# Node stage of a relational attention layer: four stages in a row against one pipeline over windows

## The chip, the cores and the metric

The kernel runs on one core of a Trainium2 chip. The metric is the device time of one execution, in microseconds; lower is better. The core's engines are TensorE (PE, with its weight loads shown apart as PEld), VectorE (DVE), ScalarE (ACT), GpSimd (POOL) and SyncE (SP, which here only issues DMAs). Each has its own instruction stream, and they meet through semaphores. Matrix products go to PSUM, which has 8 banks of 512 fp32 columns.

## The reference, cut to what matters

Four graph layers run one after another on 3125 nodes of width 128 and 50000 edges. The change touches the last one (a heterogeneous graph transformer, HGT) and, by two lines, the two graph attention layers ahead of it (GAT, layers 1 and 2). What the last layer computes:

```python
h = relu(layernorm(x))
def _decomp(x, nt, w_comp, w_basis):      # 4 bases, 8 node types
    W = (w_comp @ w_basis).reshape(T, 128, 128)
    return einsum('ni,tio->tno', x, W)[nt, arange(n)]
k, q, v = _decomp(h, node_type, ...) for each       # (n, 8 heads, 16)
kt = einsum('nhi,thij->tnhj', k, relation_att)[edge_type, src]
e = (q[dst] * kt).sum(-1) * relation_pri[edge_type] * 16 ** -0.5
a = segment_softmax(e, dst)
vt = einsum('nhi,thij->tnhj', v, relation_msg)[edge_type, src]
agg = segment_sum(a[..., None] * vt, dst)
x = x + relu(_decomp(agg, node_type, ...) + h @ loop_weight + bias)
```

The node stage is all that comes ahead of the edges: for each node its query row q, and for each node and each of 8 edge types a row of 256 numbers, kt and vt, in a table in HBM (25600 rows). The edges then gather from that table.

## The kernel before

Nodes lie in 25 windows of 128 (`WINDOWS`), a window's nodes on the 128 partitions. All of it is fp32, except the query rows, which are split in three bf16 parts (`dst_part`) for the products with one-hot matrices later. The code is written engine by engine in blocks (`nc.Block()`). Within a block each engine runs its own list, in the order written; between two blocks all engines meet. Nothing reorders the instructions.

`layer3` before, one block after another:

1. `normalise` (L389): nine VectorE instructions over all nodes (`layernorm`, L374), with one square root on ScalarE.
2. `transpose_windows` (L403): h is transposed into `h_t`, 25 products with the identity on TensorE (L414), copied by ScalarE (L422).
3. The load block: VectorE clears the two matrices `blocks_att` and `blocks_msg` (128 x 8 types x 128, block diagonal, 8 heads of 16), then SyncE issues 29 DMAs, VectorE waits for all of them (L1943), turns node types into a column per window with one TensorE product (L1934), works out `coef` (for each node its 4 base coefficients for k, v, q and the output) in `node_coefficients` (L1821, three instructions per type), and scales `blocks_att` by `relation_pri` (L1951).
4. `typed_projections` (L1833): per window three products of `h_t` with the four bases of k, v and q (128 x 512 each, L1850); VectorE adds up the four bases with the coefficients, 12 instructions per window (L1862 the first, L1865 the others), base by base and within a base over k, v, q.
5. `transpose_windows` twice, for keys and values (`k_t`, `v_t`).
6. The tables: per window four products of 128 rows with 512 columns (L1974: two for four types each of keys, two of values), copied to `ring` (two windows deep) by ScalarE (keys, L1985) and VectorE (values, L1997) and stored by SyncE, 1 MB per window (L2010). VectorE splits the query rows every third window (`split_three`, L444).

Then `attention_hgt` begins with a spill of x and h_t (L1137).

The GAT layers gather a row of 132 numbers per edge with GpSimd (L985), 128 edges in an instruction, four in a group, 104 groups in five chunks of 26, 26, 24, 18 and 10 groups, into a ring of `GAT_RING` groups. A group's place may be written again once the group was summed (`f.staged`, by L913). VectorE begins a chunk when all its rows have landed (L1055).

Of the kernel before, what the change touches and what calls it, by code (L numbers as in the profile page):

```python
# [23 lines left out]
F32 = mybir.dt.float32  # L24
# [6 lines left out]
P = 128  # L31
N_NODES = 3125
N_EDGES = 50000
D = 128
# [33 lines left out]
GAT_RING = 36  # L68
# [893 lines left out]
def attention_gat(nc, c, table, parts, weighted, make_hots):  # L962


    with ExitStack() as st:
# [28 lines left out]
        def _(sp):  # L994
            if make_hots:
# [24 lines left out]
        def _(dve):  # L1020
            chain = Chain(dve, vec_done)
            chain(nc.vector.memset(c.acc[:], 0.0))
            for k in range(N_CHUNKS + 1):
# [48 lines left out]
        def _(pe):  # L1072
            for k in range(N_CHUNKS + 1):
# [711 lines left out]
def layer2(nc, c, a):  # L1785
    with ExitStack() as st:
# [6 lines left out]
        c.acc = sb("acc", [P, WINDOWS, D + 2 * H4])  # L1793
        gat_node_phase(nc, c, a["L2_gnn_W"], True, a["L2_gnn_a_src"].rearrange("o h k -> (o h k)"),
                       a["L2_gnn_a_dst"].rearrange("o h k -> (o h k)"), rows, a_dst, parts)
        attention_gat(nc, c, c.gat_table, parts, weighted=True, make_hots=False)
# [24 lines left out]
def node_coefficients(nc, c, chain, comp, mask, product, to):  # L1821

    shape = [P, WINDOWS, 4, BASES]
    for ty in range(TYPES):
        chain(nc.vector.tensor_single_scalar(mask[:], c.node_type[:], float(ty), ALU.is_equal))
        term = to if ty == 0 else product
        chain(nc.vector.tensor_tensor(term[:], mask[:].unsqueeze(2).unsqueeze(3).to_broadcast(shape),
                                      comp[:, :, ty, :].unsqueeze(1).to_broadcast(shape), ALU.mult))
        if ty:
            chain(nc.vector.tensor_tensor(to[:], to[:], product[:], ALU.add))  # L1830
# [37 lines left out]

def layer3(nc, c, a):
    with ExitStack() as st:  # L1870
# [3 lines left out]
        coef = sb("coef", [P, WINDOWS, 4, BASES])  # L1874
        loop_w = sb("loop_w", [D, D])
        bias = sb("bias", [P, D])
        c.node_type = sb("node_type", [P, WINDOWS])
        c.h_t = sb("h_t", [D, N_PAD])
        normalise(nc, c)
        with ExitStack() as inner:  # L1880
# [3 lines left out]
            with ExitStack() as pre:  # L1884
# [4 lines left out]
                keys, values = sbp("keys", [P, WINDOWS, D]), sbp("values", [P, WINDOWS, D])  # L1889
                k_t, v_t = sbp("k_t", [D, N_PAD]), sbp("v_t", [D, N_PAD])  # L1890
                transpose_windows(nc, c, c.h, c.h_t)
                with ExitStack() as load:
                    def sbl(name, shape, dt=F32):
                        return load.enter_context(nc.sbuf_tensor(unique(c, name), shape, dt))
                    type_i = sbl("type_i", [WINDOWS, P], I32)
# [5 lines left out]
                    with semaphore(nc, c, "cleared") as cleared, semaphore(nc, c, "loaded") as loaded, \  # L1901
# [35 lines left out]
                        def _(dve):  # L1937
                            nc.vector.memset(type_i[:], 0).then_inc(cleared, 1)
                            for t in blocks:
                                nc.vector.memset(t[:], 0.0).then_inc(cleared, 1)  # L1940
# [196 lines left out]
```

## Time and profile before

| | us |
|---|---|
| median of 3 runs (lowest, highest) | 3597.74 (3596.80, 3599.88) |
| the profiled execution | 3596.86 |
| its span, first to last instruction | 3595.1 |
| of it: first transposes of the last layer to the spill ahead of its attention (L414 to L1137) | 2669.92 to 2895.47, that is 225.55 |
| mean granted TensorE clock | 0.699 of 2.4 GHz |

Around the span lie 1.76 us. Views used: busy time of each engine by stretch, the timeline (start, length, engine, line, operation, and in brackets how long the engine had been idle and what released it), groups of instructions by line, and the waits. A product of fp32 operands shows as two records on PE and two on PEld; `xN` in a timeline row counts records.

### The profile page before, as it was taken

The numbers are of one execution on the slowest core, as the hardware profiler recorded it, in microseconds if no ns is written. First come the engines' busy times: TensorE is split into PE (matmuls) and PEld (weight loads), VectorE is DVE, ScalarE is ACT, GpSimd is POOL, SyncE is SP. The second block draws the span as 40 slices with busy tenths as digits, with TensorE's granted clock in tenths as the row PEclk, the third lists the DMA queues.
The fourth block names the chain that finished last, engine by engine and source line by source line (L and its number), as shares of the span: only waits on it lengthen the run. The fifth ranks groups of instructions, "written<-read, shape, count | busy, mean of one in ns | idle before, by whom it ended". The sixth has DMA issues, their size and how long they took to land. (4 is left out here: it accounts for less than half of the span.)

```text
span 3595.1 us, 60713 instructions
## 1 busy us (share of the span) xinstructions
PE 2274.0 (63%) x17813; PEld 1976.9 (55%) x17814; DVE 2135.7 (59%) x5167; ACT 312.7 (9%) x738; POOL 1658.9 (46%) x1674
## 2 busy tenths in 40 slices
PE   3399999957999724358475244265427932655664
PEld 2399999957999623257464233154323422554442
DVE  5588888885333371347577504255559533777876
ACT  0111111101000110000000100000000311111101
POOL 0177777710000007777770077777600057777710
PEclk9699999975555655555555656576668955777887
DMA  1266666622222105456451134355410554655640
GB/s 31 92 192 186 185 186 185 187 70 68 78 76 76 61 7 149 105 153 183 133 160 58 29 105 122 98 163 137 123 34 1 228 199 132 191 176 172 195 141 18
DMA packets 268484, 439.14 MB, mean 122 GB/s; under 512 B 50325, under 2 KB 156547, under 8 KB 264611
## 3 DMA queue, kind: packets, MB, share of 16 engines
q1 hardware_dynamic: 201762, 271.75, 23.8%
q0 software_dynamic: 66560, 165.39, 18.4%
q8 instruction: 83, 1.36, 0.1%
q14 instruction: 79, 0.64, 0.1%
HBM read 329.19 MB, written 107.76 MB: 122 GB/s over the span
## 5 line engine op out<-in xcount | busy, mean ns | idle before, releaser
L985 POOL DMA_INDIRECT rows<-gat_table,idx_src x832 | 814.4, 979 | 516.0 <-POOLq L1671 263.1
L695 POOL DMA_INDIRECT rows<-rel_src_table,idx x416 | 435.2, 1046 | 298.3 <-DVE idx L1308 152.8
L935 DVE TENSOR_TENSOR acc<-acc,psum 128x136 f32 (+1 forms) x1248 | 370.7, 297 | 170.7 <-DVE acc L935 43.4
L913 PE MATMUL psum<-rows,wide_a 128*128 128x136 f32 x1664 | 360.5, 382 | 53.1 <-issue 27.5
L1131 POOL DMA_INDIRECT x_nodes<-typed_table,idx_typed x212 | 203.2, 959 | 375.2 <-DMA h_t_spill<-h_t 310.9
L913 PEld LDWEIGHTS psum<-rows,wide_a 128*128 128x128 f32 x1664 | 312.6, 272 | 65.0 <-issue 36.4
L671 PE MATMUL psum<-weighted,onehot 128*128 128x128 f32 x832 | 322.2, 491 | 0.3 <-DVE weighted L633 0.3
L1086 PE MATMUL psum<-dst_parts,onehot_t 128*128 x2496 | 256.2, 178 | 48.3 <-DVE onehot_t L707 19.8
L808 PE MATMUL psum<-ident,h_nodes 128*104 128x128 f32 (+3 forms) x80 | 20.4, 424 | 413.1 <-DVE h_nodes L1062 396.8
L1086 PEld LDWEIGHTS psum<-dst_parts,onehot_t 128*128 128x128 bf16 x2496 | 215.4, 104 | 102.8 <-issue 55.3
L571 DVE TENSOR_TENSOR onehot<-iota,dst_local 128x512 bf16<-128x512 f32 (+1 forms) x209 | 144.0, 689 | 210.4 <-PE psum L673 210.0
L1055 DVE TENSOR_TENSOR h_nodes<-rows,psum 128x160 f32<-128x160 f32 (+5 forms) x14 | 7.7, 574 | 425.4 <-DMA rows<-gat_table,idx_src 425.4
L1586 POOL TENSOR_TENSOR x_nodes<-x_nodes,h_nodes 128x3200 f32<-128x3200 f32 x1 | 6.9, 6940 | 515.4 <-SPq L1579 515.4
L808 PEld LDWEIGHTS psum<-ident,h_nodes 128*104 128x104 f32 (+3 forms) x80 | 12.8, 180 | 417.6 <-DVE h_nodes L1062 399.1
L913 PE MATMUL psum<-values,wide_a 128*128 128x144 f32 x832 | 162.3, 342 | 111.8 <-DVE values L922 75.2
L1131 POOL DMA_INDIRECT h_t<-typed_table,idx_typed x204 | 197.8, 970 | 66.7 <-issue 60.5
L671 PEld LDWEIGHTS psum<-weighted,onehot 128*128 128x128 f32 x832 | 227.2, 333 | 1.2 <-issue 1.2
L673 PEld LDWEIGHTS psum<-weighted,onehot 128*128 128x128 f32 x832 | 227.3, 333 | 0.0
L1210 PE MATMUL psum<-dst_part,onehot_t 128*128 x1248 | 159.1, 255 | 101.8 <-DVE wide_a L1162 85.2
L1386 PE MATMUL psum<-rel_hot_t,z_part 100*128 100x128 bf16 x2496 | 209.0, 219 | 0.0
L913 PEld LDWEIGHTS psum<-values,wide_a 128*128 128x128 f32 x832 | 132.4, 220 | 134.7 <-issue 126.0
L1210 PEld LDWEIGHTS psum<-dst_part,onehot_t 128*128 128x128 bf16 x1248 | 123.1, 109 | 134.1 <-issue 109.0
(380 smaller groups left out, 4298.2 us busy)
## 6 DMA issues: line engine op xcount, KB each, us to landing
wide_a<-hot_rows SPq DMA_DIRECT2D x208, 256.0 KB
stash<-values SPq DMA_DIRECT2D x104, 256.0 KB
values<-stash SPq DMA_DIRECT2D x104, 256.0 KB, 2.6
hot_rows<-wide_a SPq DMA_DIRECT2D x104, 256.0 KB
onehot_t<-hot_t_rows SPq DMA_DIRECT2D x208, 128.0 KB, 3.1
typed_table<-ring SPq DMA_DIRECT2D x25, 1024.0 KB, 3.9
edge_row<-dst_rows SPq DMA_DIRECT2D x106, 128.0 KB
edge_row<-relation_rows SPq DMA_DIRECT2D x106, 128.0 KB
```

What stands on the lines that cost most here:

```text
L571: return nc.vector.tensor_tensor(onehot[:, g], c.iota[:, 0:P].unsqueeze(1).to_broadcast([P, GROUP, P]), c.dst_pad[:, bass.ds(q * GROUP, GR ...
L671: nc.tensor.matmul(value_sums[:, js[u], :], onehot[:, g, u, :], weighted[:, g, u, 0:D], start=False, stop=False)
L673: last = nc.tensor.matmul(share_sums[:, js[u], :], onehot[:, g, u, :], weighted[:, g, u, D:width], start=False, stop=False)
L695: nc.gpsimd.indirect_dma_start(out=rows[:, g, u, :], out_offset=None, in_=table[:, :], in_offset=bass.IndirectOffsetOnAxis(ap=idx[:, g * G ...
L808: last = nc.tensor.transpose(turned_bank(f, h, n), f.logits[:, h, 0:n], c.ident[:])
L913: last = nc.tensor.matmul(f.stages[n % len(f.stages)][:, (u % 2) * f.width:(u % 2 + 1) * f.width], f.onehot[:, q % HOT_RING, u, :], f.valu ...
L935: nc.vector.tensor_tensor(c.acc[:, windows[u], :], c.acc[:, windows[u], :], f.stages[n % len(f.stages)][:, (u % 2) * f.width:(u % 2 + 1) * ...
L985: nc.gpsimd.indirect_dma_start(out=rows[:, q % GAT_RING, u, 0:GAT_ROW], out_offset=None, in_=table[:, :], in_offset=bass.IndirectOffsetOnA ...
L1086: last = nc.tensor.matmul(dst_banks[k % 2][:, at:at + H4], in_bank(f.onehot_t[:, q % ROW_RING], u, P), parts[:, windows[u], part * H4:(par ...
L1131: nc.gpsimd.indirect_dma_start(out=landing[q % LANDING][:, u, :], out_offset=None, in_=table[:, :], in_offset=bass.IndirectOffsetOnAxis(ap ...
L1210: last = nc.tensor.matmul(in_bank(query_banks[q % 2], u, D), in_bank(f.onehot_t[:, q % ROW_RING], u, P), parts[part][:, windows[u], :], st ...
L1386: nc.tensor.matmul(pre, z_parts[k][:, b, 0:D], in_bank(rel_hot_t[:, g, b], u, P), start=False, stop=False)
```

## The change

Three parts, all in the diff below.

**The coefficients move into layer 2.** `types_state`, `types_sync`, `types_tensor` and `types_vector` are new; `layer2` makes the state and hands it to `attention_gat`, which runs each part at the head of its engine's list: SyncE issues the six loads (node types and coefficients) ahead of the first one-hot loads, TensorE transposes the types ahead of its first product, VectorE works out `c.coef` after clearing `acc`. The buffers stay allocated in layer 2, and `GAT_RING` goes from 36 to 34 in both GAT layers.

**The loads of the last layer run in the block of its layer norm.** GpSimd clears `blocks`, SyncE issues 23 DMAs (7, then after the clears 16), and VectorE waits for them behind the layer norm. `blocks_att` is scaled by one instruction in place of eight.

**Stages 4 to 6 become `typed_tables`.** One block, one pipeline over the windows. In round w TensorE makes the three products of window w, transposes keys and values of window w-1, and makes the typed rows of window w-2 by eight products: four blocks of 32 rows (two heads), each with 256 columns (8 types x 32), for keys and then for values. Block r goes to PSUM bank 4+r. ScalarE takes the first base's term (L1997 of the new file), the first two bf16 parts, the copy of the transposes, and three of the four banks of typed rows; VectorE adds the other three bases, subtracts for the parts, and copies the fourth bank. `kvq`, `kv_t`, `rest` and `ring` have two places, the three base banks and the four typed banks one.

```diff
-GAT_RING = 36
+GAT_RING = 34
...
-        attention_gat(nc, c, c.gat_table, parts, weighted=True, make_hots=False)
+        attention_gat(nc, c, c.gat_table, parts, weighted=True, make_hots=False, types=types)
...
+def types_vector(nc, c, t, dve, chain, bank):
+    nc.vector.memset(t.type_i[:], 0).then_inc(t.cleared, 1)
+    dve.wait_ge(t.loaded, 16 * 6)
+    nc.vector.tensor_copy(t.type_row[:], t.type_i[:]).then_inc(t.ready, 1)
+    dve.wait_ge(t.turned, 1)
+    chain(nc.vector.tensor_copy(c.node_type[:], bank[:, 0:WINDOWS]))
...
+def typed_tables(nc, c, basis, blocks, parts):
...
+        base_banks, turn_bank, typed_banks = c.banks[0:3], c.banks[3], c.banks[4:8]
+        by_act = (0, 1, 2)
...
+            for w in range(WINDOWS + 2):            # tensor
+                if w < WINDOWS:
+                    for m in range(3):
+                        if w:
+                            pe.wait_ge(summed, terms_done(w - 1, m))
+                        nc.tensor.matmul(base_banks[m], c.h_t[:, w * P:(w + 1) * P], basis[m][:].rearrange("i b o -> i (b o)"),
+                                         start=True, stop=True).then_inc(projected, 1)
+                if 1 <= w <= WINDOWS:
+                    v = w - 1
+                    pe.wait_ge(summed, terms_done(v, 1))
+                    if v:
+                        pe.wait_ge(kv_t_ready, v)
+                    for m in range(2):
+                        last = nc.tensor.transpose(in_bank(turn_bank, m, D), kvq[:, v % 2, m, :], c.ident[:])
...
+                if w >= 2:
+                    v = w - 2
+                    pe.wait_ge(kv_t_ready, v + 1)
+                    if v:
+                        pe.wait_ge(copied_act, v * len(by_act))
+                        pe.wait_ge(copied_dve, v * (tiles - len(by_act)))
+                    for m in range(2):
+                        for r in range(tiles):
+                            rows = slice(r * heads_tile, (r + 1) * heads_tile)
+                            last = nc.tensor.matmul(typed_banks[r][:, m * TYPES * heads_tile:(m + 1) * TYPES * heads_tile],
+                                                    kv_t[rows, v % 2, m * D:(m + 1) * D],
+                                                    blocks[m][rows, :, rows], start=True, stop=True)
...
+                    for m in range(3):              # scalar, w < WINDOWS
+                        act.wait_ge(projected, 3 * w + m + 1)
+                        if w >= 2:
+                            act.wait_ge(turned, w - 1)
+                            act.wait_ge(rest_ready, w - 1)
+                        nc.scalar.activation(kvq[:, w % 2, m, :], in_bank(base_banks[m], 0, D), ACT.Copy,
+                                             scale=c.coef[:, w, m, 0:1]).then_inc(first_term, 1)
...
+                    for m in range(3):              # vector, w < WINDOWS
+                        for b in range(1, BASES):
+                            if b == 1:
+                                dve.wait_ge(first_term, 3 * w + m + 1)
+                            else:
+                                dve.wait_ge(summed, terms_done(w, m - 1) + b - 1)
+                            nc.vector.scalar_tensor_tensor(kvq[:, w % 2, m, :], in_bank(base_banks[m], b, D), c.coef[:, w, m, b:b + 1],
+                                                           kvq[:, w % 2, m, :], ALU.mult, ALU.add).then_inc(summed, 1)
...
-                typed_projections(nc, c, basis, coef, [(0, keys), (1, values), (2, c.h)])
-                transpose_windows(nc, c, keys, k_t)
-                transpose_windows(nc, c, values, v_t)
+                typed_tables(nc, c, basis, blocks, parts)
```

TensorE before, from the last products of stage 4 into the tables (`basis_...` are the bases of k, v and q):

```order
L1850 MATMUL psum<-basis_366,h_t 128x512
L1837 UNCONDITIONAL_BRANCH
L408 UNCONDITIONAL_BRANCH
L414 MATMUL psum<-ident,keys 128x128 x25
L406 UNCONDITIONAL_BRANCH
L408 UNCONDITIONAL_BRANCH
L414 MATMUL psum<-ident,values 128x128 x25
L406 UNCONDITIONAL_BRANCH
L1967 UNCONDITIONAL_BRANCH
L1974 MATMUL psum<-blocks_att,k_t 128x512 x2
L1974 MATMUL psum<-blocks_msg,v_t 128x512 x2
```

TensorE after, one round of the pipeline (the same six rows repeat):

```order
L1959 MATMUL psum<-basis_370,h_t 128x512
L1959 MATMUL psum<-basis_371,h_t 128x512
L1959 MATMUL psum<-basis_372,h_t 128x512
L1967 MATMUL psum<-ident,kvq 128x128 x2
L1978 MATMUL psum<-blocks_att,kv_t 128x256 x4
L1978 MATMUL psum<-blocks_msg,kv_t 128x256 x4
```

The three sorts of product now alternate within a window, and 8 x 256 columns of typed rows stand where 4 x 512 stood.

VectorE before, at the seam between the last sums of stage 4 and the first copies and splits of stage 6:

```order
L1865 SCALAR_TENSOR_TENSOR keys<-psum,coef,keys 128x128
L1865 SCALAR_TENSOR_TENSOR values<-psum,coef,values 128x128
L1865 SCALAR_TENSOR_TENSOR h_nodes<-psum,coef,h_nodes 128x128
L1837 UNCONDITIONAL_BRANCH
L1989 UNCONDITIONAL_BRANCH
L1997 COPY ring<-psum 128x4x128 x2
L446 CAST dst_part_359<-h_nodes 128x384
```

VectorE after, from the layer norm's end into the pipeline (the last four rows here repeat):

```order
L386 TENSOR_SCALAR h_nodes<-h_nodes 128x3200
L2114 TENSOR_SCALAR pri<-pri 128x64
L2116 TENSOR_TENSOR blocks_att<-blocks_att,pri 128x1024
L2079 UNCONDITIONAL_BRANCH
L2017 UNCONDITIONAL_BRANCH
L2027 SCALAR_TENSOR_TENSOR kvq<-psum,coef,kvq 128x128 x18
L2034 TENSOR_TENSOR rest<-kvq,dst_part_365 128x128
L2027 SCALAR_TENSOR_TENSOR kvq<-psum,coef,kvq 128x128 x9
L2034 TENSOR_TENSOR rest<-kvq,dst_part_365 128x128
L1985 COPY ring<-psum 128x2x8x32
L2046 TENSOR_TENSOR dst_part_367<-rest,dst_part_366 128x128
```

Twelve sums of a window became nine on VectorE, and one copy of 512 elements stands there in place of two. ScalarE after, one round:

```order
L1997 ACTIVATE kvq<-psum,coef 128x128 x3
L2002 CAST dst_part_365<-kvq 128x128
L2006 COPY kv_t<-psum 128x256
L1985 COPY ring<-psum 128x2x8x32 x3
L2015 CAST dst_part_366<-rest 128x128
```

Before, ScalarE had two copies a window in stage 6 and none in stage 4.

## Rows read from the trace of the kernel before

**Rows 1.** Busy of PE, PEld, DVE, ACT, POOL by stretch; clock, DMA share, GB/s.

```profile
2669.00:2677.00 8.00, 5.57 (x25) 5.20 (x25) 0.82 (x3) 3.68 (x7) 0.00 (x0) 0.59 0.00 0
2711.00:2794.00 83.00, 72.23 (x150) 27.79 (x150) 77.78 (x300) 0.00 (x0) 0.00 (x0) 0.95 0.00 1
2794.00:2804.00 10.00, 7.91 (x50) 7.49 (x50) 0.00 (x0) 6.78 (x14) 0.00 (x0) 0.78 0.00 0
2804.00:2895.00 91.00, 86.07 (x200) 37.92 (x200) 51.85 (x95) 27.13 (x51) 0.00 (x0) 0.99 0.70 289
```

**Rows 2.** Timeline of the last layer's start, up to the first base product.

```profile
2648.94 3.49 DVE L377 TENSOR_REDUCE mean<-x_nodes 128x25 f32<-128x3200 f32 x1 [1.63 <-PEq L103]
...
2669.95 5.57 PE L414 MATMUL psum<-ident,h_nodes 128*128 128x128 f32 x25 [36.19 <-PEq L391]
...
2675.34 0.75 ACT L422 COPY h_t<-psum 128x512 f32<-128x512 f32 x2 [0.27 <-PE psum L414]
...
2683.41 4.61 SPq L1923 DMA_DIRECT2D blocks_att<-in_L_gnn_relation_att  x8
...
2692.79 0.43 SPq L1928 DMA_DIRECT2D bias<-in_L_gnn_bias  x1
2696.31 0.21 DVE L1943 CAST type_row<-type_i 25x128 f32<-25x128 int32 x1 [17.55 <-DMA bias<-in_L_gnn_bias]
...
2711.33 22.85 PE L1850 MATMUL psum<-basis,h_t 128*128 128x512 f32 x46 [14.45 <-PEq L1903]
```

**Rows 3.** Timeline, VectorE in the output projection: sums that wait for each other.

```profile
3538.20 0.35 DVE L1862 TENSOR_SCALAR wide_a<-psum,coef 128x128 f32<-128x128 f32 x1 [7.94 <-PE psum L1850]
3538.59 1.12 DVE L1865 SCALAR_TENSOR_TENSOR wide_a<-psum,coef,wide_a 128x128 f32<-128x128 f32 x3
3539.63 0.34 DVE L1862 TENSOR_SCALAR wide_a<-psum,coef 128x128 f32<-128x128 f32 x1
```

**Rows 4.** Timeline of the tables, one window and the end, with the spill.

```profile
2879.93 1.88 PE L1974 MATMUL psum<-blocks_att,k_t 128*128 128x512 f32 x4
...
2881.42 1.07 ACT L1985 COPY ring<-psum 128x512 f32<-128x512 f32 x2 [2.30 <-DMA typed_table<-ring]
2881.64 1.88 PE L1974 MATMUL psum<-blocks_msg,v_t 128*128 128x512 f32 x4
...
2883.10 1.29 DVE L1997 COPY ring<-psum 128x512 f32<-128x512 f32 x2
...
2889.64 1.48 DVE L1997 COPY ring<-psum 128x512 f32<-128x512 f32 x2 [1.95 <-PE psum L1974]
...
2895.47 0.32 SPq L1137 DMA_DIRECT2D x_spill<-x_nodes  x1
```

**Rows 5.** Timeline and groups by line: small products, copies and subtractions.

```profile
2800.14 2.92 PE L414 MATMUL psum<-ident,values 128*128 128x128 f32 x25 [1.04 <-PEq L406]
...
3515.04 3.08 ACT L441 COPY loop_term<-psum 128x128 f32<-128x128 f32 x13 [0.16 <-PE psum L434]
...
2642.88 0.90 DVE L1687 TENSOR_TENSOR acc<-acc,f 128x128 f32<-128x128 f32 x4
```

**Rows 6.** Groups by line, GpSimd: busy, mean ns, idle time before and its causes.

```profile
L985 POOL DMA_INDIRECT rows<-gat_table,idx_src x832 | 814.4, 979 | 516.0 <-POOLq L1671 263.1 <-issue 247.2 <-PE psum L913 5.8
...
L144 POOL MEMSET ident<- 128x128 f32 x1 | 0.2, 204 | 0.3 <-POOLq L2129 0.3
```

**Rows 7.** Waits: total, times, longest. GpSimd over the span, VectorE 2100 to 2650.

```profile
POOL rows L985 <- PE psum L913: 5.8, 19, 0.3
...
DVE h_nodes L1055 <- DMA rows<-gat_table,idx_src: 259.5, 4, 128.2
```

**Rows 8.** Timeline: a chunk's start to its first sums (layer 1); a fetch (layer 2).

```profile
1485.86 0.90 DVE L1055 TENSOR_TENSOR h_nodes<-rows,psum 128x416 f32<-128x416 f32 x1 [91.36 <-DMA rows<-gat_table,idx_src]
...
1502.95 0.74 DVE L935 TENSOR_TENSOR acc<-acc,psum 128x136 f32 x2 [0.36 <-PE psum L913]
...
2081.24 1.65 PE L1086 MATMUL psum<-dst_parts,onehot_t 128*128 x12 [0.33 <-issue]
```

More of the change, by code:

```diff
@@ L1816, in _, with types_state, sb @@
                 chain(nc.vector.tensor_tensor(c.x[:], c.x[:], c.acc[:, :, 0:D], ALU.add))
-def node_coefficients(nc, c, chain, comp, mask, product, to):
+class Types:
+    pass
+def types_state(nc, c, a, st):
+    def sb(name, shape, dt=F32):
+        return st.enter_context(nc.sbuf_tensor(unique(c, name), shape, dt))
+    t = Types()
+    t.type_i = sb("type_i", [WINDOWS, P], I32)
+    t.type_row = sb("type_row", [WINDOWS, P])
+    t.comp = sb("comp", [P, 4, TYPES, BASES])
+    t.mask = sb("mask", [P, WINDOWS])
+    t.product = sb("product", [P, WINDOWS, 4, BASES])
+    t.cleared = st.enter_context(semaphore(nc, c, "types_cleared"))
+    t.loaded = st.enter_context(semaphore(nc, c, "types_loaded"))
+    t.ready = st.enter_context(semaphore(nc, c, "types_ready"))
+    t.turned = st.enter_context(semaphore(nc, c, "types_turned"))
+    t.node_type = a["node_type_8"]
+    t.comps = [a["L3_gnn_w_comp_k"], a["L3_gnn_w_comp_v"], a["L3_gnn_w_comp_q"], a["L3_gnn_w_comp_a"]]
+    return t
@@ new lines, in types_sync @@
+def types_sync(nc, c, t, sp):
+    sp.wait_ge(t.cleared, 1)
+    whole = (WINDOWS - 1) * P
+    sp.dma_start(t.type_i[0:WINDOWS - 1, :], t.node_type[0:whole].rearrange("(w n) -> w n", n=P)).then_inc(t.loaded, 16)
+    sp.dma_start(t.type_i[WINDOWS - 1:WINDOWS, 0:LAST_NODES],
+                 t.node_type[whole:N_NODES].rearrange("(w n) -> w n", w=1)).then_inc(t.loaded, 16)
+    for k in range(4):
+        sp.dma_start(t.comp[:, k].rearrange("p t b -> p (t b)"),
+                     t.comps[k].rearrange("t b -> (t b)").partition_broadcast(P)).then_inc(t.loaded, 16)
@@ L1824, in node_coefficients @@
     for ty in range(TYPES):
[L1825 to L1828, printed above, removed]
+        chain(nc.vector.tensor_single_scalar(t.mask[:], c.node_type[:], float(ty), ALU.is_equal))
+        term = c.coef if ty == 0 else t.product
@@ L1829, in node_coefficients @@
+        chain(nc.vector.tensor_tensor(term[:], t.mask[:].unsqueeze(2).unsqueeze(3).to_broadcast(shape),
+                                      t.comp[:, :, ty, :].unsqueeze(1).to_broadcast(shape), ALU.mult))
         if ty:
-            chain(nc.vector.tensor_tensor(to[:], to[:], product[:], ALU.add))
+            chain(nc.vector.tensor_tensor(c.coef[:], c.coef[:], t.product[:], ALU.add))
 def typed_projections(nc, c, basis, coef, jobs):
```

244 lines of the change are left out of this document (130 added, 114 removed).

## The prediction

> **What bounds the kernel now.** I read the busy time by stretch first, to find which engine paces each stage of the last layer; then the timeline at the seams, for what ends the waits; then single groups for prices. In the node stage no engine paces the whole. In the projections VectorE is busy 77.8 of 83 us and TensorE 72.2; in the tables TensorE is busy 86.1 of 91 us and VectorE 51.9 [rows 1]. Between lie 10 us of transposes, and ahead of the first base product 35.2 us (from the last copy of h_t at 2676.1 to 2711.3) in which SyncE issues loads, VectorE waits 17.55 us for them and then works alone for 15 us [rows 2]. So 225.5 us, 2669.9 to 2895.5, are spent one stage after another. The GAT layers hang on GpSimd's gathers: VectorE waited up to 128.2 us for one chunk [rows 7].
>
> **Part 1, the loads and coefficients.** The 35.2 us go, and four things come in their place.
> - The loads now run beside the layer norm, from 2648.9 to the first transposes at 2669.95 [rows 2]. Eight issues took 4.61 us there, 0.58 each. SyncE: 7 issues make 4.0 us; then it waits for two clears by GpSimd. A clear of 128 columns took 0.204 us [rows 6]; at eight times the columns that is 1.6 us, or 3.3 us for both, about when the 7 issues end. Then 16 issues in at most 9.2 us, and 3.1 us from the last issue's end to landing (2693.2 to 2696.3) [rows 2]: 16 us in all, hidden with 4 us to spare. If clears were three times as dear (10 us), some 2 us would show.
> - Scaling of `blocks_att`: one instruction of 1024 columns. One of 3200 took 3.49 us [rows 2], 1.09 ns a column; that is 1.1 us, with starts and the scaling of `pri` 1.6 us on the path (0 if it hid, 2.6 if as before).
> - In layer 2 the six loads and the coefficients (they are less than the 15 us above) stand ahead of VectorE's first chunk, where it waits 128.2 us for gathers [rows 7]. Queued behind are TensorE's first fetches (some 10 us later) and SyncE's one-hot loads (3 us of issues, after a clear of 3 us). A fetch of a group took 1.65 us and 0.33 of waiting [rows 8], so the chunk's 26 groups need 51 us of the 128. Cost 0; without that cover it would be 12 to 20 us.
> - The ring of 34: GpSimd's waits for a place were never over 0.3 us [rows 7], its gap between any two gathers (247.2 us before 811) [rows 6]. A gather with its gap is 1.28 us, a group 5.1. From a gathered chunk to its first sums pass 17.1 us (1485.86 to 1502.95) [rows 8], 3.4 groups; a chunk has at most 26, so a place is free 29.4 groups after it was filled, and with 34 there are 23 us to spare. The last chunk (groups 94 to 103) now wraps at 102, so three instructions on its chain become six: 0.5 us in each of two layers, **1.0 us lost** (0 to 2).
>
> Transposes of h stay as they are (6.15 us to the last copy), and the pipeline starts 0.3 us after them: 2669.95 + 1.6 + 6.15 + 0.3 = **2678.0**.
>
> **Part 2, the pipeline.** The period of a window is the largest of three sums and the loops between them.
>
> TensorE: the three base products. Four records of 512 columns stand 1.71 us apart from the next four [rows 4], 0.43 each; six of them make 2.57. Two transposes at 2.92/25 = 0.117 [rows 5]: 0.23. The typed rows stream 8 x 256 columns, just as many as the 4 x 512 before, which took 3.43 us [rows 4]. What is new is that block r uses rows 32r to 32r+31 of the array and a bank of its own, so products can lie over one another. No row here shows that. Bounds: all four blocks side by side, 3.43/4 = 0.86; none, 3.43. I take 1.93. Each fp32 product is two records on the same rows, with its own weight load of 0.19 us (37.92 us for 200) before each [rows 1]; the second record of a block cannot start before the first is through, so only it and the first record of the next block overlap. In a chain of 8 products that is 8 + 1 steps of 0.214 us. I take the weight loads as no shorter with 32 rows; 16 in 1.93 us are 0.12 each, and among the transposes 25 records with as many loads passed at 0.117 [rows 5]. For going to 32-row blocks and back I add twice the tail of a record, 1.88 - 4 x 0.43 = 0.16 us: 0.32 (0 to 0.6). Sum **5.05 us** a window.
>
> VectorE: nine sums. Where each waits for the one before, four of them take 3539.63 - 3538.20 = 1.43 us, that is three steps of 0.39 and one of 0.26 [rows 3]. Now three chains of three, 6 x 0.39 + 3 x 0.26 = 3.12. Two subtractions at 0.20 [rows 5] and one copy at 0.60 (two in 1.29) [rows 4]: 4.1 us, with handovers 4.2 to 4.35.
>
> ScalarE: three first terms and two casts at 3.08/13 = 0.24 [rows 5], the copy of 256 columns 0.37, three bank copies at 0.54 (two in 1.07) [rows 4]: 3.2 us. The table DMA passed at one MB per 3.43 us before with the DMA engines 0.70 busy [rows 1, 4]; at 5 us it has room, and its two places too.
>
> Loops: the base banks have one place, so a product waits for VectorE's three sums of the window before: 0.86 + 0.3 + 1.04 = 2.2 us, below the period. VectorE's last subtraction of a round waits for ScalarE's last cast, which waits for TensorE's typed rows; that path passes two windows in about 7.5 us, 3.8 a window. Neither binds. TensorE sets the end, at 5.05.
>
> Filling costs about 0.8 us (TensorE waits for the first sums), and behind the last product come 1.3 us of copies and, from the last copy's end at 2891.12 to the spill at 2895.47, 4.35 us [rows 4]: 6.5 us. So 25 x 5.05 + 6.5 = 132.8, and the spill is issued at 2678.0 + 132.8 = 2810.8 in place of 2895.5. That is 84.7 us, less 1.0 for the ring: **83.7 us**. Everything behind, from the spill on, has the same instructions. 3596.86 - 83.7 = 3513.2; the median stood 0.9 above the profiled execution, so **3514**.
>
> **Rivals.**
> - *The blocks of 32 rows run fully side by side.* TensorE 2.57 + 0.23 + 0.86 to 1.12 + 0.32 = 4.0 to 4.2, and VectorE sets the end at 4.35: 25 x 0.70 = 17.5 us less, **3496.5**. For it: four rows of weights do not touch each other and each has its bank. Against: the records come in pairs on one block. The Trainium skill, "TensorE: Matmul & The Clock Gate", Part 3, states just this overlap and gives a speedup of 3.07 for four blocks of 32 rows and 512 columns; by it the typed rows would take 3.43/3.07 = 1.12 us, an estimate, and the time would be this rival's. No row here shows such blocks.
> - *They don't overlap.* The change then does not do what it says: 2.57 + 0.23 + 3.43 + 0.32 = 6.55 a window, 37.5 us more: **3551.5**. For it: nothing in the trace shows two products at once. The only gain is then the seams.
> - *TensorE at its lower level, slower than before.* The tables ran at a granted clock of 0.99, full 2.4 GHz, and so did most of the projections; the transposes of h began at 1.2 GHz (0.59 over the stretch) after 36 us of idleness [rows 1, 2]. If products that use a quarter of the array, with gaps at each change of kind, let the clock fall to 1.2 GHz, a window costs 2 x 5.05 = 10.1: 126 us more, **3640**. It would decide from 8.4 us a window, (2895.5 - 2678.0 - 6.5 - 1.0)/25. Against: TensorE would be busy nearly without a break.
> - *The loads are not hidden* (clears beside VectorE slow both): up to 10 us on any of these, inside the range.
>
> **How the numbers follow.** Forecast (half overlap, 4.8 to 5.4 a window): 0.50, 3505 to 3524. Full overlap: 0.25. None: 0.17. Clock or another stall past 8.4 us: 0.05. Something between none and that: 0.03. The range from 3490 to 3558 holds the first three with their unknowns (the switch 0 to 0.6 us a window is 8 us down and 7 up; the loads). A measurement of this kernel can tell about 0.2%, 7 us, from no change: faster 0.93, within it 0.02, slower 0.05.
>
> **What would show it.** Right: the first base product about 33 us earlier than 2711; the window's period near 5 us with TensorE busy almost all of it; typed-row records that start closer than they last; the spill near 2811; VectorE idle some 0.8 us a window, waiting for ScalarE's first terms or the typed rows. A period of 4.3 with VectorE full means full overlap; typed rows that take 3.4 us mean none; a granted clock near 0.5 in the stage is the slow rival. In layer 2 the first chunk must start as late as before, and GpSimd's waits must stay at 0.3 us. I am wrong altogether if a wait inside the pipeline that I placed under its cover (base bank, `rest_ready`, last cast) ends the period.

## The result and the profile after

| | before | after |
|---|---|---|
| median (lowest to highest), us | 3597.43 (3596.80 to 3599.88), 4 runs | 3497.44 (3495.78 to 3502.09), 4 runs |
| the profiled execution, and its span | 3596.86, 3595.1 | 3495.78, 3494.0 |
| first transposes of the last layer to the spill | 225.55 | 119.35 |
| mean granted TensorE clock | 0.699 | 0.692 |

The ratio is 0.9723 with a 95% interval of 0.9706 to 0.974: 100 us faster. The forecast was 3514 with a range of 3490 to 3558. The time lies in the range, and almost exactly on the first rival (3496.5), blocks fully side by side. In a few executions, one of the kernel before among them, TensorE's granted clock stays high through layer 0 and the time is some 160 us shorter; no median and no comparison behind this table counts them, and the one trace that is of such an execution (`seam_warm`) is read only from its last layer's start on.

Where the 101.1 us between the two spans went, by the timelines: the stage from the first transposes to the spill is 106.2 us shorter; the last layer begins 2.4 us later (2651.36 against 2648.94), of which 1.9 are there already at the first gather of layer 1 (1356.46 against 1354.53), that is, ahead of all that the change touches; from its begin to the first transposes it takes 1.5 us more; and behind the spill come 1.2 us more.

The stretches of the stage in the kernel after, by busy time (the columns of [rows 1]): layer norm with the loads, transposes of h, pipeline.

```profile
2649.00:2671.00 22.00, 0.00 (x0) 0.00 (x0) 19.81 (x10) 1.51 (x2) 1.84 (x2) 0.50 0.25 62
2671.00:2679.00 8.00, 4.38 (x25) 4.17 (x25) 2.26 (x3) 3.46 (x7) 0.00 (x0) 0.63 0.00 0
2679.00:2790.00 111.00, 104.14 (x600) 50.35 (x600) 97.66 (x300) 80.24 (x226) 0.00 (x0) 0.97 0.56 229
```

Where [rows 1] had a stretch with VectorE busy and ScalarE at nothing, and another with TensorE busy and VectorE at half, one stretch now has all three at work, the DMA too, and TensorE's granted clock is 0.97 of 2.4 GHz.

The seam, from the layer norm's begin to the first base product, in the timeline (against [rows 2]):

```profile
2651.32 0.95 POOL L2086 MEMSET blocks_att<- 128x1024 f32 x1 [53.75 <-POOLq L103]
2651.36 3.49 DVE L377 TENSOR_REDUCE mean<-x_nodes 128x25 f32<-128x3200 f32 x1 [1.66 <-PEq L103]
...
2658.93 3.74 SPq L2100 DMA_DIRECT2D blocks_msg<-in_L_gnn_relation_msg  x8
...
2670.01 1.83 DVE L386 TENSOR_SCALAR h_nodes<-h_nodes 128x3200 f32<-128x3200 f32 x1
2671.88 0.20 DVE L2114 TENSOR_SCALAR pri<-pri 128x64 f32<-128x64 f32 x1
2672.11 1.23 DVE L2116 TENSOR_TENSOR blocks_att<-blocks_att,pri 128x1024 f32<-128x1024 f32 x1
...
2673.87 4.38 PE L414 MATMUL psum<-ident,h_nodes 128*128 128x128 f32 x25 [37.71 <-PEq L2079]
...
2679.34 5.90 PE L1959 MATMUL psum<-basis,h_t 128*128 128x512 f32 x12 [1.09 <-PEq L406]
```

VectorE goes from L386 to L2114 without a wait: the issue of the last load ended at 2662.67 (2658.93 + 3.74), nine microseconds ahead. The first base product is at 2679.34, forecast was 2678.0.

One round of the pipeline, TensorE's and VectorE's rows of the timeline. In brackets stands the idle time ahead of an instruction; of the rows shown here only the weight load (PEld) has one.

```profile
2741.06 3.17 DVE L2027 SCALAR_TENSOR_TENSOR kvq<-psum,coef,kvq 128x128 f32<-128x128 f32 x9
2741.16 0.38 PE L1967 MATMUL psum<-ident,kvq 128*128 128x128 f32 x2
...
2741.47 0.71 PE L1978 MATMUL psum<-blocks_att,kv_t 32*128 32x256 f32 x8
...
2742.01 0.61 PE L1978 MATMUL psum<-blocks_msg,kv_t 32*128 32x256 f32 x8
2742.55 0.30 PEld L1959 LDWEIGHTS psum<-basis,h_t 128*128 128x128 f32 x2 [0.33 <-DVE kvq L2027]
2742.55 2.87 PE L1959 MATMUL psum<-basis,h_t 128*128 128x512 f32 x6
...
2744.15 0.28 DVE L2034 TENSOR_TENSOR rest<-kvq,dst_part 128x128 f32<-128x128 f32 x1
...
2744.35 0.68 DVE L1985 COPY ring<-psum 128x512 f32<-128x512 f32 x1
...
2744.95 0.28 DVE L2046 TENSOR_TENSOR dst_part<-rest,dst_part 128x128 bf16<-128x128 f32 x1
2745.15 3.17 DVE L2027 SCALAR_TENSOR_TENSOR kvq<-psum,coef,kvq 128x128 f32<-128x128 f32 x9
```

From one row of nine sums to the next are 4.09 us, and it is 4.08 to 4.10 in every round from 2692 to 2774. VectorE's rows have no bracket in any of these rounds: it waits for no other engine. The sixteen records of the typed rows take 2742.55 - 2741.47 = 1.08 us, where eight records of full rows took 3.43 [rows 4].

The end, against [rows 4]:

```profile
2782.04 0.71 PE L1978 MATMUL psum<-blocks_att,kv_t 32*128 32x256 f32 x8 [1.48 <-DVE ring L1985]
...
2785.22 1.24 PE L1978 MATMUL psum<-blocks_att,kv_t 32*128 32x256 f32 x8 [1.66 <-ACT ring L1985]
...
2793.22 0.32 SPq L1143 DMA_DIRECT2D x_spill<-x_nodes  x1
```

The last sums end at 2781.1, and the spill comes 12.1 us later: the typed rows of two windows are still to be made, each must wait for the copies of the one before out of its one-place banks, and in the last round TensorE, idle for most of the time by then and at a granted clock of 0.50 (2785 to 2788), takes 1.24 us where it took 0.71.

### The profile page after: what moved, and what is told of

The parts are those of the page before. It is cut to its first block and busy times, and to the rows that moved or that the text cites. A ratio compares the mean times of both kernels' runs of the same rounds, so it can differ in the third digit from the quotient of the medians.

```text
span 3494.0 us, 61295 instructions
## 1 busy us (share of the span) xinstructions
PE 2215.2 (63%) x18013; PEld 1959.9 (56%) x18014; DVE 2100.4 (60%) x5067; ACT 359.1 (10%) x901; POOL 1662.1 (48%) x1676
## 5 line engine op out<-in xcount | busy, mean ns | idle before, releaser
L1059 DVE TENSOR_TENSOR h_nodes<-rows,psum 128x128 f32<-128x128 f32 (+4 forms) x16 | 7.8, 519 | 407.1 <-DMA rows<-gat_table,idx_src 407.1
```

## The experiments

The questions: how far do the blocks of 32 rows overlap and by what rule; which engine sets 4.09 us; how much each part of the change brings; and where the margin of the ring ends. A timeline row's start against the same row one round later is the period; behind the first rounds it varies by no more than 0.02 us, single rounds apart (one of 4.26 in `block_by_block`), so differences of some hundredths a window can be read although the time itself can't tell them.

**Full rows in the pipeline**

```diff
-                        for r in range(tiles):
-                            ... kv_t[rows, v % 2, m * D:(m + 1) * D], blocks[m][rows, :, rows]
+                        for g in range(2):
+                            nc.tensor.matmul(typed_banks[2 * m + g][:, :], kv_t[:, v % 2, m * D:(m + 1) * D],
+                                             blocks[m][:, 4 * g:4 * g + 4, :].rearrange("p t d -> p (t d)"), ...)
```

> The changed kernel with its typed rows made as before the change: per window four products of 128 rows with 512 columns in place of eight of 32 rows with 256; all else, the pipeline and its waits, stays. Theory (the four blocks of 32 rows lie over one another): TensorE's round becomes 2.70 (base products) + 0.31 (transposes) + 3.43 = 6.4 us in place of 4.09, so 25 x 2.35 = 59 us more, about 3555. Rival (the period of the changed kernel comes from a loop of waits between the engines, and what the typed rows cost on TensorE hardly matters): under 20 us more, below 3516.

3546.52 us against 3594.46 of before in the same runs, ratio 0.9863 (0.9849 to 0.9877). One round of its timeline, TensorE:

```profile
2737.98 0.38 PE L1967 MATMUL psum<-ident,kvq 128*128 128x128 f32 x2
...
2738.20 1.88 PE L1977 MATMUL psum<-blocks_att,kv_t 128*128 128x512 f32 x4
...
2741.64 2.74 PE L1959 MATMUL psum<-basis,h_t 128*128 128x512 f32 x6
...
2744.21 0.38 PE L1967 MATMUL psum<-ident,kvq 128*128 128x128 f32 x2
```

Transposes 0.22, typed rows 3.44, base products 2.57: 6.23 us. These are the prices of the prediction within a hundredth (0.23, 3.43, 2.57), and TensorE sets the period. The expectation (6.4 us, 3555) was 0.2 us a round too high: it took the transposes and base products as long as beside blocks (0.31 and 2.70), and with full rows they are shorter. The blocks bring 6.23 - 4.09 = 2.14 us a window; from the first base product to the spill it is 164.1 us here and 113.9 in the changed kernel, 50.2 more.

**The same blocks in another order**

```diff
-                    for m in range(2):
-                        for r in range(tiles):
+                    for r in range(tiles):
+                        for m in range(2):
```

> Only the order of the eight 32-row products of a window changes: the keys' and the values' product of one block now follow each other, then the next block, so four records in a row use the same 32 rows. Theory A (the array takes a record as soon as its own block is free, and records of other blocks pass those that wait): typed rows stay at 1.07 us a window, period 4.09, time 3497. Theory B (records start strictly in order, so the first that waits for its own block holds back all behind it; with that, only 3 of 15 borders overlap): 13 steps of 0.214 = 2.8 us, period 5.8, time 3540.

3496.95 us, ratio 0.9726 (0.9713 to 0.974). Its typed rows and the base product behind them:

```profile
2741.80 0.73 PE L1978 MATMUL psum<-blocks_att,kv_t 32*128 32x256 f32 x8
...
2742.34 0.63 PE L1978 MATMUL psum<-blocks_msg,kv_t 32*128 32x256 f32 x8
...
2742.90 2.84 PE L1959 MATMUL psum<-basis,h_t 128*128 128x512 f32 x6
```

1.10 us in place of 1.08, period 4.09. The total of sixteen records already speaks for theory A. A narrow stretch of each trace shows the records themselves, here the products of L1978 that run within 2741.46 to 2741.50 in the changed kernel, and within 2741.79 to 2742.33 in this one:

```profile
L1978 PE MATMUL psum<-blocks_att,kv_t x4: 478/478/478, 2741.5 to 2741.5; 32*128 32x256 f32 x4
```

```profile
L1978 PE MATMUL psum<-blocks_att,kv_t x8: 374/426/478, 2741.8 to 2742.2; 32*128 32x256 f32 x8
```

In the changed kernel four records of 0.478 us start within 0.04 us: four products run at once. In this one, all eight records of the keys start ahead of the first one of the values (2742.34), although the first block's values now stand third and fourth in program order. So it is theory A: four records in a row on the same 32 rows do not hold back the records of other blocks behind them. A strict order was the assumption behind the forecast's 1.93 us, and it is refuted, by the records and by the time (3540 expected of it).

**Blocks of 64 rows**

```diff
-                        for r in range(tiles):
-                            rows = slice(r * heads_tile, (r + 1) * heads_tile)
+                        for g in range(2):
+                            rows = slice(g * 64, (g + 1) * 64)
...
```

> The typed rows of a window by four products of 64 rows with 512 columns (two blocks of 64 rows in place of four of 32; as many columns streamed, four banks). Theory (the blocks lie over one another, as many at once as there are): they take 3.43/2 = 1.72 us a window where four blocks took 1.07 and the full rows 3.44; TensorE needs 2.57 + 0.31 + 1.72 = 4.6 to 4.7 us and sets the period again, 25 x 0.6 = 15 us more than with 32 rows: 3510. Rival (only the last record of one product lies over the first of the next, half overlap as in the forecast): about 2.2 us, period 5.1, 3521.

3515.53 us, ratio 0.9768 (0.9752 to 0.9784).

```profile
2739.51 2.84 PE L1959 MATMUL psum<-basis,h_t 128*128 128x512 f32 x6
...
2742.19 0.38 PE L1967 MATMUL psum<-ident,kvq 128*128 128x128 f32 x2
...
2742.50 1.13 PE L1978 MATMUL psum<-blocks_att,kv_t 64*128 64x512 f32 x4
...
2744.42 1.55 PE L1959 MATMUL psum<-basis,h_t 128*128 128x512 f32 x3
```

Typed rows 1.92 us, transposes to typed rows 0.31, base products 2.68, period 4.91. The period lies between the two expectations, and the three kernels together say why. Over the bare parts (2.57, 0.22, and 3.44 divided by the number of blocks) stand: with two blocks 4.91 - 2.57 - 0.22 - 1.72 = 0.40 us, with four (the period of 4.06 below, where TensorE sets it) 4.06 - 2.57 - 0.22 - 0.86 = 0.41, with one 0.00. So the three periods fit a complete overlap for two blocks and for four, and a cost of 0.4 us a round for going to blocks and back that is the same for both; that all of the 0.4 is switching, and none of it overlap that is missing, is the simplest reading and was not tested by itself. It is spread: 0.09 ahead of the typed rows, some 0.2 in them, 0.11 in the base products behind.

**Only the keys' typed rows** (the values' products are left out)

```diff
-                    for m in range(2):
+                    for m in range(1):
...
```

> Leaves out the four value products of each window (their half of the rows is whatever the bank held), so TensorE has 0.53 us less a window; VectorE and ScalarE do the same as before. Theory 1 (VectorE's nine sums, two subtractions and one copy set the period of 4.09): the period stays within 0.05 of 4.09 and the time at 3497. Theory 2 (TensorE sets it: its records follow each other without a gap in the trace): the period falls towards 3.6, time 3485.

3494.81 us, ratio 0.9721 (0.9707 to 0.9735). Busy time in 80 us of the pipeline, first the changed kernel, then this one:

```profile
2700.00:2780.00 80.00, 79.43 (x476) 38.67 (x474) 75.84 (x237) 62.31 (x177) 0.00 (x0) 1.00 0.63 258
```

```profile
2700.00:2780.00 80.00, 78.95 (x317) 29.14 (x316) 75.91 (x235) 62.43 (x177) 0.00 (x0) 1.00 0.61 253
```

A third of TensorE's records are gone, the period stays 4.09, and VectorE's figure (the third) is the same. So VectorE sets the period, theory 1. Note TensorE's figure (the first), which did not fall with its work. The reason is the length of a record, here of all base products in these 80 us (min/median/max in ns):

```profile
L1959 PE MATMUL psum<-basis,h_t x117: 592/593/697, 2699.6 to 2778.3; 128*128 128x512 f32 x117
```

Six of them take 2.57 us with full rows, so one can start 0.43 us behind the one before, but it lasts 0.59 or more, so its tail covers a short wait of the next, and the engine looks busy throughout. One sees the wait on the weight loads, in this kernel's timeline:

```profile
2738.91 0.30 PEld L1959 LDWEIGHTS psum<-basis,h_t 128*128 128x128 f32 x2 [0.45 <-DVE kvq L2026]
2738.91 3.19 PE L1959 MATMUL psum<-basis,h_t 128*128 128x512 f32 x6
...
2739.95 0.30 PEld L1959 LDWEIGHTS psum<-basis,h_t 128*128 128x128 f32 x2 [0.74 <-DVE kvq L2026]
```

**VectorE's sums in two other orders**

The first, base by base over k, v, q:

```diff
-                    for m in range(3):
-                        for b in range(1, BASES):
+                    for b in range(1, BASES):
+                        for m in range(3):
...
```

> VectorE's nine sums of a window run base by base over k, v, q instead of three chained ones for each, so that none waits for the sum just ahead of it (0.26 in place of 0.39 us apart: 2.34 + 1.0 for the others = 3.35 us a window). Theory 1 (VectorE sets the period of 4.09): it falls to what TensorE needs, 2.57 + 0.31 + 1.07 = 3.95 to 4.0, and the time by 2 to 3 us, to 3494. Theory 2 (TensorE or the loop of waits over the one-place base banks sets it): 4.09 stays, or rises, since all three banks come free only near the end of the nine.

3511.68 us, ratio 0.977 (0.9756 to 0.9784): slower than the changed kernel by more than the intervals, where I had expected 3494. It is theory 2's "or rises", and by more than a little: period 4.72. As the new order makes a longer loop of its own, this run says nothing on which engine sets 4.09.

```profile
2739.60 2.84 PE L1959 MATMUL psum<-basis,h_t 128*128 128x512 f32 x6 [0.58 <-DVE kvq L2027]
...
2742.48 0.37 ACT L1997 ACTIVATE kvq<-psum,coef 128x128 f32<-128x128 f32 x1 [0.49 <-PE psum L1959]
...
2742.88 1.90 DVE L2027 SCALAR_TENSOR_TENSOR kvq<-psum,coef,kvq 128x128 f32<-128x128 f32 x7 [0.51 <-ACT kvq L1997]
...
2744.32 2.84 PE L1959 MATMUL psum<-basis,h_t 128*128 128x512 f32 x6 [0.58 <-DVE kvq L2027]
```

VectorE now can't go on until q's first term is there, that is, until all three base products are through (2739.60 to 2742.48), then seven sums follow 0.26 apart, of which k's last is the fifth, and only then is k's bank free for the next window (2744.32). 2.88 + 0.40 + 1.44 = 4.72: a loop over the one-place banks, which nobody's busy time shows.

The second keeps k's bank early, yet puts another instruction between two sums of one chain:

```diff
+        order = [(0, 1), "split", (0, 2), (1, 1), (0, 3), (1, 2), (2, 1), (1, 3), (2, 2), "rest", (2, 3), "copy"]
...
```

> VectorE's nine sums of a window so ordered that almost no one waits for the sum just ahead of it, while the first base bank still comes free early (k1, last split, k2, v1, k3, v2, q1, v3, q2, subtraction, q3, bank copy). VectorE then needs 9 x 0.26 + 1.0 = 3.35 us a window. Theory (VectorE alone set the period of 4.09, and the loss in the spread order came from the first bank being freed last): the period falls to what TensorE needs, 3.95 to 4.0, and the time by 2 to 3 us, to 3494. Rival (a loop over the one-place base banks binds again): 4.1 or more, 3497 or more.

3494.83 us against 3598.67 of before in the same runs, ratio 0.9711 (0.9694 to 0.9727).

```profile
2740.47 0.38 PE L1974 MATMUL psum<-ident,kvq 128*128 128x128 f32 x2
...
2740.78 0.71 PE L1985 MATMUL psum<-blocks_att,kv_t 32*128 32x256 f32 x8
...
2741.85 2.84 PE L1966 MATMUL psum<-basis,h_t 128*128 128x512 f32 x6
...
2744.05 0.35 DVE L2035 SCALAR_TENSOR_TENSOR kvq<-psum,coef,kvq 128x128 f32<-128x128 f32 x1 [0.65 <-ACT kvq L2004]
...
2744.53 0.38 PE L1974 MATMUL psum<-ident,kvq 128*128 128x128 f32 x2
```

VectorE now waits 0.65 us a round, and TensorE sets a period of 4.06: 0.31 + 1.07 + 2.68. I had expected 3.95 to 4.0, with 0.1 us of switching too few. It gains 0.03 us a window and 0.8 us in fill and tail; its interval overlaps that of the changed kernel, so it is not shown faster. But it says that the changed kernel's period stands within 0.03 us of TensorE's own bound.

**The first part of the change alone** (projections, transposes and tables as before)

```diff
-                typed_tables(nc, c, basis, blocks, parts)
+                typed_projections(nc, c, basis, c.coef, [(0, keys), (1, values), (2, c.h)])
+                transpose_windows(nc, c, keys, k_t)
+                ...
```

> The first part of the change alone: coefficients worked out in layer 2, ring of 34, loads and clears beside the layer norm, one instruction for the scaling; projections, transposes and tables as before, one stage after another. Expected by the prediction: 35.2 us gone, 1.6 + 0.3 in their place, 1.0 for the ring: 32 us less than before, about 3563; the other 65 us or so of the whole gain of 100 then belong to the pipeline with its 32-row products. Rival (part of the first part's gain is only there because the pipeline hides what it moves): less than 25 us.

3565.10 us against 3598.67 of before in the same runs, ratio 0.9907 (0.9891 to 0.9924): 33.6 us less, 32 expected.

```profile
2652.18 3.49 DVE L377 TENSOR_REDUCE mean<-x_nodes 128x25 f32<-128x3200 f32 x1 [1.66 <-PEq L103]
...
2674.69 4.47 PE L414 MATMUL psum<-ident,h_nodes 128*128 128x128 f32 x25 [37.71 <-PEq L2081]
...
2680.25 20.31 PE L1904 MATMUL psum<-basis,h_t 128*128 128x512 f32 x46 [1.10 <-PEq L406]
```

From the layer norm's begin to the first base product 28.1 us in place of 62.4 [rows 2], so 34.3 gone. The spill is at 2861.2, 180.95 us behind the first base product where before it was 184.1: TensorE comes straight from the transposes, where it had been idle 14.45 us, and starts at a granted clock of 1.00 in place of 0.50 (2680 to 2682 here, 2711 to 2715 before); its first 46 records take 20.31 us in place of 22.85, 2.5 of the 3.2 us. With the full rows in the pipeline these 180.95 us become 164.1, with blocks 113.9. From the layer norm's begin to the spill the gain is thus 37 us by the first part, 17 by the pipelining, 50 by the blocks, added in this order.

**The ring of 28 and of 30**

> The changed kernel with GAT_RING = 28 in place of 34. The prediction put a place free 29.4 groups after it was filled. If that is right, GpSimd now stands still 1.4 groups (7 us) in each of the two chunks of 26 groups that follow the first, in both layers: waits on the sums of 14 us a layer, 28 us in all, and up to that much in time: 3505 to 3525. If places come free much sooner (sums keep ahead), GpSimd's waits stay at 0.3 us each and the time at 3497.

3532.83 us, 35 more than the changed kernel's 3497.44 and above the 3505 to 3525 expected. In GpSimd's timeline four gathers stand like this one, at 1504.91, 1649.02, 2231.77 and 2375.19, with 9.34, 10.02, 9.02 and 10.09 us:

```profile
1504.91 0.95 POOL L985 DMA_INDIRECT rows<-gat_table,idx_src  x1 [9.34 <-PE psum L913]
```

Exactly the four places expected, with 9.6 us each in place of 7: 1.9 groups of 5.1 us, so a place is free 29.9 groups after it was filled.

> The changed kernel with GAT_RING = 30. With 28 GpSimd waited 37 us longer than with 34 and the last layer began 35.4 us later. If these are four stalls of 9.2 us (one for each of the two full chunks behind the first, in two layers), 1.8 groups each, a place is free 29.8 groups after it was filled, and with 30 next to nothing is left: GpSimd's waits under 12 us in all, time 3495 to 3500. If every group behind the 28th waited instead (sums that cannot keep pace with the gathers), 30 costs nearly as much as 28: 3520 or more.

3496.57 us, and GpSimd's waits for a place are 6.4 us in all. The prediction's reckoning of the margin (29.4 groups) holds to half a group, and 34 keeps four groups in hand that nothing uses.

**The seam taken into the pipeline, three steps**

First: h is transposed a window ahead inside the pipeline, and GpSimd scales `blocks_att` beside the layer norm; the sums are in the skewed order.

```diff
-                transpose_windows(nc, c, c.h, c.h_t)
+                    if w + 1 < WINDOWS:
+                        pe.wait_ge(h_turned, w + 1)
+                        last = nc.tensor.transpose(turn_bank[:, 2 * D:3 * D], c.h[:, w + 1, :], c.ident[:])
...
-                        chain(nc.vector.tensor_tensor(b4, b4, pri[:]..., ALU.mult))
+                        scaled(nc.gpsimd.tensor_tensor(b4, b4, pri[:]..., ALU.mult))
```

> The skewed order of sums, and the seam ahead of the pipeline taken into it: h of a window is transposed inside the pipeline one round ahead (one product more on TensorE, one copy more on ScalarE a window), and blocks_att is scaled by GpSimd in the block of the layer norm, so VectorE does not scale. Theory (TensorE's own work sets the period of 4.06 once VectorE has slack): the period becomes 4.06 + 0.12 = 4.18, 3.0 us more in all; the first base product comes 7.5 us after the norm's end now (2671.83 to 2679.34) and about 1.2 us after it then, 6.3 less; TensorE starts cold, at 1.2 GHz, for about its first two rounds, 2 to 4 us more: net 1 us less to 1 us more than the skewed kernel, 3494 to 3496. Rival (the cold start costs nothing, since the first rounds wait for VectorE anyway): 3 us less, 3491.

Second, in the same block:

```diff
+                        pe.wait_ge(c.stats_ready, 1)
+                        for n in range(5):
+                            nc.tensor.matmul(c.banks[n % 2], c.ident[:], c.iota[:], start=True, stop=True)
```

> As the kernel with the seam taken in, and TensorE makes five products of the identity, whose results nobody reads, while VectorE ends the layer norm (from the square root on, 6 us). If the cold start is what the seam kernel loses, its first rounds now run at 2.4 GHz and the time falls by 2 to 4 us, to 3491; if not, no change.

Third, with three such products:

```diff
-    chain(nc.vector.tensor_tensor(c.h[:], c.h[:], c.rstd[:]..., ALU.mult))
-    chain(nc.vector.tensor_single_scalar(c.h[:], c.h[:], 0.0, ALU.max))
+    chain(nc.vector.scalar_tensor_tensor(c.h[:], c.h[:], 0.0, c.rstd[:]..., ALU.max, ALU.mult))
```

> As the warmed kernel, and in every layer norm the last two instructions (times rstd, 3.49 us, then maximum with zero, 1.83 us) become one (maximum, then times rstd: the same value, as rstd is positive), in all four layers. Expected: one instruction of 3.49 us in place of the two, 1.86 us less in each of the layers where VectorE ends the norm alone, 7.4 us in all, 3484. Rival (the combined form takes longer than 3.49 us, as a product with a column on each partition might): the gain shrinks by what it takes more, four times.

Medians 3505.7, 3506.0 and 3504.2 us: all three some 10 us slower than the skewed kernel, where 3494 to 3496, 3491 and 3484 had been expected. The stage itself did as expected in the first two: from the layer norm's begin to the spill the skewed kernel takes 140.2 us (2650.9 to 2791.1), the first of these 140.1, the second, warmed, 137.4, the third 137.0; the period is 4.17. The loss lies ahead of the last layer, which begins at 2667.4. All gathers of layers 1 and 2, by their line, with how long one takes on GpSimd, min/median/max in ns, in the skewed kernel and in the first of these:

```profile
L985 POOL DMA_INDIRECT rows<-gat_table,idx_src x832: 940/947/1456, 1356.0 to 2596.4; - x167
```

```profile
L985 POOL DMA_INDIRECT rows<-gat_table,idx_src x832: 951/955/1497, 1357.4 to 2613.0; - x167
```

Their means are 981 and 999 ns, in all 816.1 and 831.1 us, with the same idle time: 15 us, on the path in both layers, although nothing in those layers was changed. The gathers of the other layers did not slow down (means of 1049 against 1048 ns, 963 against 963). All three kernels have it (means of 999, 997 and 1001 ns) and none of the nine others, nor the kernels before and after (979 to 982). What they share are the two arithmetic instructions on GpSimd and the transposes in the pipeline; which of the two it is, if either, and how, was not tried and stays open.

GpSimd's scaling also touched VectorE. In the first kernel's timeline:

```profile
2680.72 1.93 POOL L2117 TENSOR_TENSOR blocks_att<-blocks_att,pri 128x1024 f32<-128x1024 f32 x1
2681.74 0.94 DVE L382 TENSOR_SCALAR rstd<-rstd 128x25 f32<-128x25 f32 x1
```

L382 takes 0.18 us in the changed kernel; here it lasts 0.94, until GpSimd's instruction ends. The reduction ahead of it (L381, from 2678.22) also ran beside GpSimd's instruction and kept its 3.49 us. The third kernel's one instruction in place of two took the same 3.49 us, yet the warming products ran on past the norm's end by some 1.4 us and ate most of it in the last layer; the begin of the last layer moved by 2.4 us of the 5.6 expected, and where the rest went was not followed.

## Why the prediction was right, and where not

By its steps:

- **The 35.2 us of loads and coefficients go: right.** 34.3 us in the kernel with that part alone, against 35.2 less 1.6 and 0.3. The issues of the loads took from 2651.31 to 2662.67, 11.4 us, where the forecast had 13.2 (16 with the landing), since a clear cost 0.95 us and not 1.6, and eight issues 3.74 in place of 4.61. Scaling: 0.20 + 1.23, forecast 1.6.
- **Types and coefficients in layer 2 at no cost: right.** VectorE's waits for gathers fell from 259.5 to 241.0 us there [rows 7], by the work put ahead of them (its first wait from 128.2 to 109.9), and the first chunk, still released by its gathers, started under 0.5 us later counted from the first gather of layer 1.
- **Ring of 34, 1.0 us: right within what can be read.** From the first gather to the last layer 1294.9 us against 1294.4, so 0.5 more, for the ring and the coefficients together. The margin was tested at 28 and 30.
- **TensorE 5.05 us a window and the bound: wrong, by one term.** Base products 2.57 and transposes 0.22 were right, the switch cost 0.41 in place of 0.32, inside its bounds. The typed rows were put at 1.93 us, since of a block's second record "only it and the first record of the next block overlap". That step failed: blocks overlap fully, both records of a product included, in either order, which leaves 0.86 us. The error is 1.07 - 0.09 = 0.98 us a window.
- **Then VectorE sets the end at 4.2 to 4.35: the rival's mechanism, with 4.09.** Its sum of 4.1 needed no handover on top: VectorE does not wait for the others at all. Removing work from TensorE changed nothing (keys only), removing VectorE's pauses moved the period to 4.06.
- **Fill and tail 6.5 us: wrong, 11.6** (113.9 less 25 x 4.09). The prediction let only 1.3 us of copies and the 4.35 us to the spill follow the last product; behind VectorE's last sums (2781.1) there are two windows of typed rows, one after another, and 12.1 us pass to the spill. This took back 5 of the 24 us that the shorter period (0.96 x 25) gave over the forecast.
- **The clock rival: no sign.** 1.00 from 2700 to 2780 and 0.97 over the stage; only the last round, after idle time, was slow. A granted clock of 0.50 did matter for a few us at three places, each behind idle time: the first base products of the kernel before (2711 to 2715), the begin of the transposes (2673.8 to 2676), the unwarmed seam (2689 to 2692).

The sum, against the forecast's span of 3511.4: the first base product comes 1.3 us later than forecast, from it to the spill are 18.9 us less (24.0 - 5.1), behind the spill 1.2 more, and the 1.0 that the forecast had for the ring on top is already in the later start and comes off: 17.4 us under it, that is 3494.0.

So the range held because it was wide enough for three outcomes, not because the forecast's mechanism did. That the time stands within 1 us of the full-overlap rival (3496.5) is in part luck: that rival had VectorE's period 0.26 us too long, 6.5 us in all, and the end 5.1 us too short, and the two nearly cancel.

The Trainium skill, "TensorE: Matmul & The Clock Gate", Part 3, had the overlap, with a speedup of 3.07 for four blocks of 32 rows and 512 columns; the blocks here stream 256. The runs agree in kind: 3.44 / 1.07 = 3.2 for the typed rows alone, 3.44 / 1.27 = 2.7 with all of the switching, 4.0 without any. It had a chance of 0.25 in the forecast. It should have had the larger one: what stood against it was only that the records come in pairs on one block, and that says nothing on the other blocks.

## What to carry to other kernels

Products that use 32 of the 128 rows, each block with its own bank, ran side by side in both orders tried, so block diagonal weights are worth splitting: count columns divided by the number of blocks, and some 0.4 us a round for going there and back. Once two engines stand as close as here (4.09 and 4.06 us), an order that is shorter for one of them can close a longer loop through a buffer with one place; follow that buffer round before reordering. And this pipeline's tail is as many windows as TensorE's last step lies behind its first, two: count it from the last step of the engine that sets the pace, not from the last product.

## What the runs showed of the hardware

- Four blocks of 32 rows and two of 64 ran side by side: the periods fit 0.86 and 1.72 us of 3.44, plus 0.4 us a round to switch. Records of other blocks start ahead of one that stands before them in program order and needs a block that is taken. Weight loads of 32 rows came at 8 in 0.31 to 0.42 us; they are no limit either, where the forecast took them as no shorter than 0.117 apiece.
- TensorE's busy time hides short waits: a record of 512 columns lasts 0.59 to 0.70 us and the next can start 0.43 us behind it (78.95 of 80 us busy with a third of the records gone).
- A small VectorE instruction took 0.94 us in place of 0.18 beside an arithmetic instruction of GpSimd; no such thing shows beside GpSimd's clears of 0.95 us, where L377 kept its 3.49.
- Gathers on GpSimd grew from 981 to 999 ns on average in layers that a change did not touch. The cause is open.
